# A two-stream decoder kernel: the order in which five engines take their steps is drawn anew

**Trace summary.** One profiled execution on the slowest core, in us unless ns is written; L12 is line 12 of the kernel. 1 busy time (PEld: TensorE's weight loads), 2 busy tenths in 40 slices (PEclk: granted clock), 3 DMA queues, 4 the chain that ended last, 5 costly groups with the idle time before them and its releaser, 6 DMA issues.

```text
span 695.8 us, 8997 instructions
## 1 busy us (share of the span) xinstructions
PE 565.9 (81%) x3668; PEld 332.2 (48%) x3668; DVE 387.2 (56%) x595; ACT 258.1 (37%) x380; POOL 157.7 (23%) x113
## 2 busy tenths in 40 slices
PE   6497759898999998968846687857686899999995
PEld 3165436775464644423212233423354467667664
DVE  6556126765444328696799998997665132311101
ACT  1053423554341332324423213525163547643231
POOL 3003200000000013263667535555021100010000
PEclk9888667997699999998978578997798799999998
DMA  5195010011000000042000010000100000000000
GB/s 183 33 384 213 5 25 3 2 62 61 1 1 0 1 0 1 0 158 85 0 0 0 0 33 0 1 0 3 45 2 1 4 13 1 1 1 16 1 1 16
DMA packets 7769, 23.63 MB, mean 34 GB/s; under 512 B 1456, under 2 KB 3120, under 8 KB 6960
## 3 DMA queue, kind: packets, MB, share of 16 engines
q1 hardware_dynamic: 7728, 23.06, 9.6%
HBM read 20.96 MB, written 0.52 MB: 31 GB/s over the span
## 4 chain that ended last, share of the span: by engine, by line
PE 56%; DVE 22%; ACT 6%; SPq 6%; issue 6%; POOL 3%; DMA 1%; DVEq 0%; ACTq 0%; POOLq 0%
PE banks L930 50%; DVE KMS L871 7%; SPq L275 6%; PE banks L958 4%; DVE MX L651 3%; DVE BIG L654 3%; DVE KMS L857 2%; DVE KMS L876 2%; ACT BIG L452 2%; PE banks L936 1%; ACT BIG L457 1%; POOL RS L374 1%; DVE ST L631 1%; DMA KMS<-KT 1%; ACT X L469 1%
## 5 line engine op out<-in xcount | busy, mean ns | idle before, releaser
L425 POOL TENSOR_TENSOR KMS<-V,BIG 128x1024 f32<-128x1024 f32 x32 | 87.7, 2746 | 93.2 <-ACT V L558 93.2
L930 PEld LDWEIGHTS banks<-moe,BIG 128*128 128x128 f32 x768 | 91.2, 194 | 18.6 <-issue 11.7
L374 POOL TENSOR_TENSOR RS<-VE,minus_half 128x4 f32<-128x4 f32 x16 | 18.2, 1137 | 359.7 <-DVE VE L641 359.7
L930 PE MATMUL banks<-moe,BIG 128*128 128x128 f32 x768 | 92.2, 277 | 2.9 <-DVE BIG L821 2.2
L930 PE MATMUL banks<-SPLITS,select_b 96*128 96x512 bf16 (+2 forms) x128 | 52.0, 426 | 51.7 <-DVE KMS L876 32.2
L651 DVE TENSOR_REDUCE MX<-banks 128x16 f32<-128x1024 f32 (+2 forms) x40 | 44.6, 1115 | 75.0 <-PE banks L930 75.0
L871 DVE TENSOR_TENSOR_SCAN KMS<-KMS 128x1024 f32<-128x1024 f32 x32 | 79.7, 2492 | 7.3 <-POOL KMS L425 7.2
L930 PE MATMUL banks<-KMS,second 128*128 128x512 f32 x128 | 79.0, 751 | 2.6 <-DVE KMS L876 2.6
L452 ACT ACTIVATE BIG<-BIG 128x1024 f32<-128x1024 f32 (+1 forms) x40 | 38.8, 972 | 80.2 <-DVE BIG L654 80.1
L930 PE MATMUL banks<-KMS,moe 128*128 128x512 f32 x128 | 63.6, 624 | 1.6 <-DVE KMS L919 1.6
L930 PEld LDWEIGHTS banks<-SPLITS,select_b 96*128 96x128 bf16 (+2 forms) x128 | 12.2, 101 | 105.3 <-DVE KMS L876 39.5
(11 more groups left out here) (156 smaller groups left out, 739.8 us busy)
## 6 DMA issues: line engine op xcount, KB each, us to landing
KMC<-in_ctx_keys_dram SPq DMA_DIRECT2D x2, 2048.0 KB, 12.9
moe<-in_w_dram SPq DMA_DIRECT2D x8, 512.0 KB, 13.5
KMC<-in_wide_keys_dram SPq DMA_DIRECT2D x2, 1024.0 KB, 4.8
moe<-in_w2b_dram SPq DMA_DIRECT2D x4, 512.0 KB, 8.2
KMS<-KT SPq DMA_DIRECT2D x96, 16.0 KB
V<-in_ones_at_dram SPq DMA_DIRECT2D x2, 576.0 KB, 7.6
V<-in_ctx_values_dram SPq DMA_DIRECT2D x2, 576.0 KB, 13.9
mid<-in_mid_dram SPq DMA_DIRECT2D x1, 1128.0 KB, 11.7
```

The costliest lines, as they stand in the source:

```text
L374: nc.gpsimd.tensor_tensor(RS[s][:, :], VE[s][:, :], minus_half[:, :], ALU.pow).then_inc(sem["rstd_ready"][s], 1)
L425: nc.gpsimd.tensor_tensor(states(s, n), key_copies(s, n).unsqueeze(1).broadcast_to([P, 2, TOK]), XU[s], ALU.mult).then_inc(sem["drive_read ...
L930: return nc.tensor.matmul(out_, lhsT, rhs, start=start, stop=stop, skip_group_check=True)
```

**Starting point.**

| what | value |
|---|---|
| time, median of 3 runs | 697.69 us (694.21 to 698.05) |
| the profiled execution's own time | 697.61 us |
| its span | 695.8 us |
| PE (TensorE matmul) busy | 565.9 us, 81% |
| PEld (weight load, overlaps PE) busy | 332.2 us, 48% |
| DVE busy | 387.2 us, 56% |
| ACT busy | 258.1 us, 37% |
| POOL busy | 157.7 us, 23% |

**Computes.**

```python
x = _layernorm(x + _L0_attn_ref(x, ...))             # causal, 16 heads of 8, rotary q and k
x = _layernorm(x + _L0_xattn_ref(x, ctx_2048, ...))  # 16 heads, keys of the context and of x
x = _layernorm(x + _L0_ffn_ref(x, ...))              # 8 experts, best 2, silu(gate) * up, 128 -> 256 -> 128
x = _layernorm(x + _L1_attn_ref(x, ...))             # in_proj, conv of 4 taps, scan with 16 states, out_proj
x = _layernorm(x + _L1_xattn_ref(ctx_2048, x, ...))  # 8 heads of 16, masked
x = _layernorm(x + _L1_ffn_ref(x, ...))              # attention of 16 heads, then 8 experts, best 1, gelu, 128 -> 512 -> 128

# the scan of _L1_attn_ref, for each token
state = state * (1.0 - dtv[..., None] * kk[:, None, :]) + (x_t * dtv)[..., None] * k_t[:, None, :]
y_t = jnp.einsum('bdn,bn->bd', state, q_t)
```

**Modification.** Only the five strings are replaced. Every string has the same number of turns of each stream as before, so every instruction, wait, operand and buffer stays; what is new is how the steps of the two streams are merged on each engine. The strings were drawn from durations in a trace.

```diff
--- before.py
+++ after.py
@@ -23,24 +23,24 @@
 DSTATE = 16
 DTR = 64
 
-PE_TURNS = ("000111001010010011000110010101111101000111000000011000100101100011010011101001101010110111010010"
-    "101000000000100000010010100000000001001000100011000000100010111111101010010110101011111101111111"
-    "101001111110110000101000100000000100001011011001000100000100000000000010110010010000111001011111"
-    "100101110111101100110101111001101101001111110101111111111111101010011100100000110010101011100111"
-    "110000000001001100000001100010001000011100110010100010010101000000101001011111101111111111111111"
-    "11111111111111111111111111")
-ACT_TURNS = ("000101101000110111010100011100000010101010101011001010110110101000100011000011100100000011011000"
-    "001100111100110101000000100100111110010000000001100110001100111111010100110110010111001111011110"
-    "001100000011001010110111100100010010011000010010011010001100100100100100010100111111011111111111"
-    "1111111111111111")
-DVE_TURNS = ("010000011111000011110000001100001111001100001111111100000000001100001100100111001001110001011111"
-    "000011110011110000111100000000000100100000000001100011000010011111111111111101001111100010010110"
-    "000000001111110001110011010111000111000010101100011000000000111000011000010000100010001011000011"
-    "111001011001100001111100110001011010001111010011010101100001110010111111111000101110000001100001"
-    "111001111000111101111001001000101100110110111111011110111111011111111100001111111111")
-POOL_TURNS = ("010110001001101001100000000000000001110010111010111000101010111000111111100100111110001111111001"
+PE_TURNS = ("000111001010000110001110010101101000110010110001000011000110010110001100101101010110111000101100"
+    "000010010100100000010100010010100000000000000000000101101101111111010111101110001110011111101111"
+    "111101001101011000100101000000000100010100001000101000010000100000000100000000101000100111101111"
+    "011110100111010111001011100101110101111111101111010111011111011100111010010101001000101111110101"
+    "110010001000000000001001110000011000010111010011010010010101000001010010101111111111111111111111"
+    "11111111111111111111111101")
+ACT_TURNS = ("000101010100110101000011010011010000110101001010101011011001100001010100110011101000000011011001"
+    "010001101111000011000000100110010011001000100000000011001111110011001100110011001101101101100110"
+    "110110011000001011110101101100000010010010111000010001111010010100100100100100111111111111111111"
+    "1111111111111101")
+DVE_TURNS = ("010000011111000011100100001100001111001000011111111100000000000000111001001100001111000011011000"
+    "111100110000111111000000000000000000000011011000110001111000111111111111101111111110000000000010"
+    "110100001111111010101110011100101100000101001111000000000000000100010100010001000001010000011100"
+    "111001100001111000111001011001001100100110000001110001111111111111001100110010011001100111100000"
+    "011001111111100000001111001111111110001111111111011110111111011111111111111100001111")
+POOL_TURNS = ("100100000011111001100000000000000011100000011011010111001011100011111001001111111110001111111001"
     "1")
-SP_TURNS = ("01100101100110011")
+SP_TURNS = ("01010101100110101")
 
 
 def columns(*pairs):
```

**After the run.** The kernel now needs 3.6% less time.

The kernel takes 671.62 us (median; 668.19 to 673.2), against 697.26 us for the kernel before in the same comparison: a ratio of 0.9636, 95% interval 0.9595 to 0.9677, or 25.6 us less by the medians. The forecast was 692 us, a gain of 5.7 us from the 697.7 us on record, in a range of 681 to 705.

What follows compares the result with a forecast made beforehand. The prediction took PE to bound the first and last expert blocks and DVE the scans. From 697.7 us it took 4.6 us for one state of lead and 1 us for PE's waits, giving 692 us, range 681 to 705.

Steps and rivals of the forecast that it cites:

- Stream 0's lead: At stream 1's entry into its scan block, stream 0 is four PE steps, one state, further; worth about 4.6 us.
- The term: One state's DVE work, 4.6 us, taken out of the stretch where both streams want DVE, shortens that stretch by about that.
- three stages that an engine fills: First expert block: PE 85.97 of 87 us busy; scans: DVE 83.04 of 87; last expert block: PE 77.57 of 87.
- the term of 1 us: PE's waits for the query product (34.8 us) and masked keys' transfers (18.1 us) can shrink, about 1 us net, an estimate.
- PE's time was taken as fixed: In the two expert blocks PE time is fixed, as no instruction is added or removed; only the bounding engine's idle time changes.
- The opposite outcome: Steps ahead of their data hold up both streams: two more 7.3 us waits, less 4.6 us, 708 us; slower chance 0.27.
- The last product of stream 0: Its move to the end shifts work inside a stage that PE fills, worth nothing.

**Why the prediction was right in its direction and far off in its size.**

**The cause.** The change took 25.6 us off 697.3 us, where a gain of 5.7 us had been forecast, and no single place carries it. With the new order only up to the point where stream 1 ends its first expert block (304 us into the kernel before), the kernel was 9.7 us faster; with the new order only from there on, 10.2 us faster. In the second part the traces show why: stream 0 leaves its scans earlier. With that part alone the two streams' last scans ended 104 us apart instead of 82 us, so stream 0's later matmuls ran on PE beside stream 1's scans, which are bound by DVE. When stream 1's last scan ended, PE had 1176 matmuls left instead of 1288, and the rest of the kernel took 189 us instead of 205 us. In the first part, the merge of the two streams' attention blocks is shown for a piece: 17 neighbouring places of PE's string, put into the old kernel alone with their neighbours on ACT and DVE, made it 4.2 us faster. Where the remaining 5.5 us of the first part arise is not shown; the order of the loads changes there too and was not tried alone.

**Stream 0's lead was the right mechanism, counted too small.** The prediction said that stream 0 is four PE steps, one of the scan's 16 states, further when stream 1 enters its scan block. It counted at the projection with which that block opens (step 104 of a stream on PE), and the count is off: by the strings, stream 0 has taken 133 steps there before and 139 after, one and a half states more. At the first spread (step 107, the first matmul for a state), three steps of stream 1 later, it has taken 143 and 155: three states more. DVE agrees: ahead of stream 1's reciprocal, 6.5 us long, it ran eight of stream 0's scans in the kernel before and eleven in the kernel after. Three states at the prediction's own 4.6 us each would have been 13.8 us.

**The term was booked in the wrong account.** The prediction said that a state done early would shorten the stretch in which both streams want DVE, by 4.6 us. The whole stretch of the scans, from stream 0's first to stream 1's last, took 206 us before and 209 us with the second part's new order alone, with DVE about nine tenths busy in both. The gain came later and on another engine: PE had room in that stretch (148 of 206 us busy) and used it for stream 0's next blocks, so the stretch behind it, in which PE is the fullest engine, had less left to do. With the new order in the scans and the blocks just behind them, and the old one in the last expert blocks, 6.9 us of the gain remained.

**The attention blocks got next to nothing.** The prediction named three stages that an engine fills, and gave PE's waits for the query product and for the masked keys about 1 us net, since as many turns looked worse as better. The attention blocks ahead of the first expert block, where most of the second kind of wait lies, are in none of the three stages. From 66 to 111 us PE had been busy for 30.5 of 45 us, at a granted clock of 0.61, so both waits and slow matmuls were there to be gained. The same PE steps took some 35 us after, at 0.75. The 17 places of PE's string, with their neighbours on ACT and DVE, gave 4.2 us and the whole first part 9.7 us, so the term of 1 us was too small by far.

**PE's time was taken as fixed.** The prediction reasoned that with the same instructions only idle time can change. PE's busy time for the same matmuls fell from 565.9 to 550.4 us, while the mean granted clock rose from 0.878 to 0.911.

**The total of a wait said little.** The prediction named PE's waits for the query product (34.8 us) and for the masked keys (18.1 us) as those that could shrink. They came to 31.6 and 26.1 us in a kernel that is 25.6 us faster, and the longest one was 7.9 us instead of 7.3 us. In the kernel with the 17 places new, 4.2 us faster, PE's wait for stream 0's masked keys was as long as before (5.9 us, against 5.5 us); it began 8 us earlier, and other work stood behind it.

**The opposite outcome.** A kernel slowed by steps put ahead of their data, at 708 us, did not come about for the whole change. The mechanism is real, though: with only stream 1's sum, reciprocal and product put off by three states on DVE, in one block, and no other engine changed, the kernel was 8.8 us slower. PE waited 12.3 us for decay products, where it had waited 3.6 us, and longest for one of stream 0, which stood on DVE behind that block. The Trainium skill, "PSUM — Partial Sum Buffer", section "Engine vs sequencer instructions", says that the queues of ScalarE, VectorE and GpSimd are strictly first in, first out and that matmuls start in program order; the trace of that run agrees: its longest wait for a decay product is 7.2 us, and the later steps of both streams on PE stood behind it.

**The last product of stream 0**, moved to the end, was given no value of its own. The runs do not settle it: with the last expert blocks in the old order the second part's gain was 6.9 us instead of 10.2 us, a difference that is not clear of noise.

**What stays open.** How much of the 25.6 us the higher clock is worth by itself, apart from the waits, is not settled. Five matmuls put into one wait of 5.5 us, with every order as before, left the time where it was (ratio 0.9988, interval 0.9963 to 1.0012), and in eight of ten executions the mean clock of the kernel as well. The mean clock alone does not carry the gain: one execution of the new order had a mean clock of 0.894 and took 671.29 us, and one of the old order had 0.890 and took 692.49 us. The two parts together make 19.9 us of the 25.6 us; whether having both adds the rest is not clear of noise either.

**What to carry to other kernels.**

When two streams share in-order engines, ask of a new merge how far one stream is ahead at the moment when the other starts its long work on the full engine. Count that lead at more than one step, and on the full engine too: here it was one and a half states at the opening projection and three at the first spread, three steps later. Price it by the work that it lets the idle engine do inside that stretch, and look for the gain behind the stretch. A stretch in which no engine is full, and in which the matrix engine runs at its lower clock, can have something to gain too. A step of one stream that is put ahead of what the other stream's chain needs next can make the kernel slower, even if it only changes places on one engine.

**What the runs showed of the hardware.**

- Behind one long wait the matrix engine was slow for a while. From 94.4 to 115 us of the kernel before, behind a wait of 5.5 us, the clock was 0.53 (the lower of its two levels for nearly all of the time), and a transpose of eight 128x128 blocks took 1.97 us, against 1.09 us later (the two lines below). The Trainium skill, "TensorE: Matmul & The Clock Gate", section "HAM oscillation — how this bites in real kernels", describes this: waits between bursts of matmuls bring the lower clock back, and the next burst starts slow. The trace agrees.
- Which stretches fall under the lower clock differs between executions of one kernel. Executions of the kernel with five matmuls more had mean clocks of 0.880 to 0.897 and took 688.94 to 696.86 us, the shortest times at the highest clocks. In other kernels of this case the two did not go together: with the first part new, one execution had 0.888 and took 681.01 us, another had 0.897 and took 687.38 us. A single profile is not enough to price the clock.

```profile
105.00 1.97 PE L958 MATMUL banks<-second,BIG 128*128 128x128 f32 x8
...
114.04 1.09 PE L958 MATMUL banks<-second,BIG 128*128 128x128 f32 x8
```
